# A ring of six places instead of four between VectorE, ScalarE and GpSimd, in a vision tower with a product-key expert layer

## The chip, the cores and the metric

One core of one Trainium2 chip runs the whole program in one launch. The metric is the device time in microseconds (us), median of the runs; smaller is better. Engines are named as in the profile: PE (TensorE matmuls), PEld (its weight loads), DVE (VectorE), ACT (ScalarE), POOL (GpSimd) and SP (SyncE, which issues the DMAs).

## The reference, cut to what matters

The input is 64 images of 96 x 96, cut into 36 patches each: 2304 tokens of 256 features. A token embedding, a gated scan and an MLP come first; they take the first third of the time and are not touched. The last layer is the one that matters here:

```python
q = jnp.einsum('bnd,de->bne', x, w_q)              # then normalised over all tokens
sim = jnp.einsum('pbnhd,hkpd->pbnhk', q, keys)     # 16 groups of 64 similarities
sx, ix = jax.lax.top_k(sim[0], 8)
sy, iy = jax.lax.top_k(sim[1], 8)
...                                                # 64 pair sums per head, the best 8 picked
scores, pk = jax.lax.top_k(all_scores, 8)
h = gelu_new(jnp.einsum('bnd,bnhkd->bnhk', x, down_embed[indices]))
h = jax.nn.softmax(scores, axis=-1) * h
out = jnp.einsum('bnhk,bnhkd->bnd', h, up_embed[indices])
```

Each token picks 8 experts of 4096 in each of 8 heads.

## The kernel before

Nothing is gathered. The 2304 tokens are worked through in nine blocks (`i`) of 256 tokens, each block in two tiles (`r` = 0 and 1, `T = 2 * i + r`) of 128. The 4096 experts are a grid of 128 x 32. For every block PE multiplies the tokens by the whole down table (`down`, L835) and ACT applies the gelu (`gelus`, L646), which leaves an activation for every expert and token in `acts`. For each tile DVE picks the experts and builds one-hot rows from the picks (`hots`, L1292 to L1314); PE turns these into a dense matrix of weights, 128 x 32 for each token (`spread`, L933). Activation times weight is the product, and PE multiplies the products by the whole up table (`up`, L946).

The change sits at the product. For one tile there are eight chunks of 128 x 512, and each chunk goes through three engines:

- `products` (L1316, the instruction at L1323) on DVE: activation from SBUF times weight from PSUM, written as 32 bit into a place of `ring`.
- `product_parts` (L650, L655) on ACT: the place is copied as 16 bit, the upper part.
- `product_rests` (L531, L536) on POOL: place minus upper part, written as 16 bit, the lower part. This is the last reader of the place.

The ring has four places of 128 x 512 in 32 bit. Semaphore `s_lo` counts POOL's rests; PE adds `RING` to it once at the start (L890), so that the first products find free places, and `up` waits for eight rests of its tile on top of that (L942). Product `ch` waits for two things (L1320 and L1321): its part of the weights from `spread`, and the rest that frees its place.

```python
dve.wait_ge(s_g, (2 * i + r) * 8 + ch + 1)
dve.wait_ge(s_lo, (2 * i + r) * 8 + ch + 1)
```

`spread` works in four units of 64 matmuls, two chunks each, into four PSUM banks. Unit `u` waits for the products that empty its banks (L927): unit 2 for products 0 and 1, unit 3 for products 2 and 3.

The order of each engine's work is written out by hand and unrolled over the blocks; semaphores tie the engines together. In a middle block DVE runs: eight products of tile r = 0; `hots` of the tile r = 1; `final` (L1332); eight products of tile r = 1; then `choices` for the two tiles of the next block, which is `top_keys` (L1224 to L1235), `top_pairs` (L1242 to L1263) and `experts` for its first tile, `top_keys` for its second tile, `weights`, `top_pairs` and `experts`, and `hots` of the first tile. PE runs: the four units of `spread` for r = 0 with pieces of the last block's `up` between them, the rest of that `up` with the first tile's similarities (`sim`, L909), the four units for r = 1 with pieces of `down` between them, `up` for r = 0 with the second tile's similarities, and the rest of the next block's `down`. ACT copies each half of the similarities from PSUM (`copy_sims`, L634), and `top_keys` waits for these copies. POOL runs the sixteen rests, then for each tile the softmax exponentials (L518, and the power at L521), and a feature split (L528).

In the last block there are no choices; `up` for both tiles ends the program.

Of the kernel before, what the change touches and what calls it, by code (L numbers as in the profile page):

```python
# [15 lines left out]
P = 128  # L16
# [20 lines left out]
FOLD_AT, SIM_AT, TURN_FIRST, GATE = 7, 14, 7, 8  # L37
SHIFT, GROUP = 4, 4
GROUPS = EB // GROUP
RING = 4  # L40
AHEAD = 8
BQ = EB // 2
PAIRS = P // 2
# [46 lines left out]
def vit_tower_kernel(nc, t):  # L90
    ctx = ExitStack()
    with ctx:
# [3 lines left out]
        def sb(name, shape, dt=F32):  # L96
            return ctx.enter_context(nc.sbuf_tensor(name, shape, dt))
# [17 lines left out]
        def carve(*shape, dt=F32):  # L115
            n = int(np.prod(shape)) // (1 if dt == F32 else 2)
            v = arena[:, at[0]:at[0] + n]
            at[0] += n
            assert at[0] <= ARENA, at[0]
            if dt != F32:  # L120
                v = v.bitcast(dt)
            if len(shape) == 2:
                v = v.rearrange("p (a b) -> p a b", a=shape[0])
            elif len(shape) == 3:
                v = v.rearrange("p (a b c) -> p a b c", a=shape[0], b=shape[1])
            elif len(shape) == 4:
                v = v.rearrange("p (a b c d) -> p a b c d", a=shape[0], b=shape[1], c=shape[2])
            return v
# [38 lines left out]
        up_parts = carve(EB, 2, DIM, dt=F16)  # L167
        feat_parts = [carve(2, DC * GT, dt=F16)]
        res_row = [carve(DIM)]
        ring = carve(RING, 512)  # L170
        assert at[0] <= acts_at
        at[0] = acts_at
        acts = carve(2, EB, GT)
# [75 lines left out]
        at_a, at_b, wt_hi = turned[:, 0], turned[:, 1], turned[:, 2]  # L249
        wt_lo = sb("wt_lo", [P, PAIRS, 2], F16)  # L250

        up_store = nc.dram_tensor("up_parts_dram", (P, EB, 2, DIM), F16, kind="Internal").ap()

# [185 lines left out]
        def _(pool):  # L440
# [90 lines left out]
            def product_rests(i, par, r):  # L531

                for ch in range(8):
                    pool.wait_ge(s_hi, (2 * i + r) * 8 + ch + 1)
                    at = r * P + ch % 2 * PAIRS + ch // 2 * UNIT
                    pool.tensor_tensor(act_parts[:, par, :, at:at + 16, 1],  # L536
                                       ring[:, ch % RING, :].rearrange("p (b t) -> p b t", t=16),
                                       act_parts[:, par, :, at:at + 16, 0], ALU.subtract).then_inc(s_lo, 1)

            def block_rests(i, par):  # L540
                product_rests(i, par, 0)
                product_rests(i, par, 1)
                exps_step(2 * i + 2)
                if i + 2 < NBLK:
                    split_features(i + 2, feat_parts[par], par)
                exps_step(2 * i + 3)
# [4 lines left out]
            for i in range(NBLK - 1):  # L551
                block_rests(i, i % 2)
            product_rests(NBLK - 1, 0, 0)
            product_rests(NBLK - 1, 0, 1)

        @block.scalar
        def _(act):
# [91 lines left out]
            def product_parts(i, par, r, first, end):  # L650

                for ch in range(first, end):
                    act.wait_ge(s_gf, (2 * i + r) * 8 + ch + 1 + 4)
                    at = r * P + ch % 2 * PAIRS + ch // 2 * UNIT
                    nc.scalar.activation(act_parts[:, par, :, at:at + 16, 0],  # L655
                                         ring[:, ch % RING, :].rearrange("p (b t) -> p b t", t=16),
                                         ACT.Copy).then_inc(s_hi, 1)

# [19 lines left out]
            copy_turned(0)  # L679
            gelus(1, 1, TURN_FIRST, BQ)  # L680
            product_parts(0, 0, 0, 0, 4)
            copy_turned(1)
            product_parts(0, 0, 0, 4, 8)
            copy_sims(2, True)
            product_parts(0, 0, 1, 0, 8)
            copy_sims(3, True)
            split_features(feat_parts[0], 0, 32)
# [29 lines left out]
        def _(pe):  # L717
# [171 lines left out]
            pe.sem_inc(s_of, 2)  # L889
            pe.sem_inc(s_lo, RING)  # L890

# [47 lines left out]
            def up(i, par, r, first, end):  # L939

                if first == 0:
                    pe.wait_ge(s_lo, (2 * i + r) * 8 + 8 + RING)  # L942
                    pe.wait_ge(s_of, 2 * i + r + 2)
# [79 lines left out]
        def _(dve):  # L1023
            V = nc.vector
# [14 lines left out]
            with dve.Fori(0, HALVES) as hf:  # L1039
# [40 lines left out]
                for kind, k in ROW_STEPS:  # L1080
# [10 lines left out]
                    elif kind == "G":  # L1091

                        dve.wait_ge(s_outf, hf * OUT_USES + OUT_USE[kind, k] + 3 * DC + OB)
                        a, b, c = gates[:, 0], gates[:, 1], gates[:, 2]
# [221 lines left out]
            def products(i, par, r):  # L1316

                dve.wait_ge(s_a, 16 * i + 16 + 2)
                for ch in range(PAIRS // 8):
                    dve.wait_ge(s_g, (2 * i + r) * 8 + ch + 1)  # L1320
                    dve.wait_ge(s_lo, (2 * i + r) * 8 + ch + 1)  # L1321
                    at = r * P + ch % 2 * PAIRS + ch // 2 * UNIT
                    V.scalar_tensor_tensor(out=ring[:, ch % RING, :].rearrange("p (b t) -> p b t", t=16),  # L1323
                                           in0=acts[:, par, :, at:at + 16], scalar=prod_scale[:, 0:1],
                                           in1=ps[:, 2 + ch % 4, :].rearrange("p (t b) -> p b t", b=EB),
                                           op0=ALU.mult, op1=ALU.mult).then_inc(s_gf, 1)
# [39 lines left out]
            experts(1, lk)  # L1366
            weights(1, 1, lk)
            products(0, 0, 0)
            hots(1, lk)
            products(0, 0, 1)  # L1370
            choices(0, lk)
            pre = start_chain + n[0]

            def full_block(i, par, lk):
                products(i, par, 0)
                hots(2 * i + 1, lk)
                final(i - 1, 1)
                products(i, par, 1)
                choices(i, lk)
# [72 lines left out]
```

## Time and profile before

| | us |
|---|---|
| median of 3 runs (931.26 to 936.39) | 935.16 |
| the profiled execution | 932.1 |
| its span | 930.3 |
| PE busy (89% of the span) | 825.8 |
| DVE busy (77%) | 713.2 |
| POOL busy (51%) | 472.6 |
| ACT busy (35%) | 328.4 |
| all 144 products on DVE | 102.7 |
| all 144 upper parts on ACT | 104.9 |
| all 144 rests on POOL | 230.0 |

A row of the profile names a line of the kernel, its engine, the operation, output and input by the program's names, the shape, and the count. A row of the timeline begins with the start and the duration in us, counted from the start of the span; consecutive instructions of a line are merged, and then the duration runs from the first start to the last end. What stands in brackets is how long the engine sat idle before it, and what ended that. An engine can also be slow inside an instruction: a duration far above that of the same shape elsewhere is a wait that no bracket shows. `arena` is one large SBUF tensor in which most others are carved, the ring too.

### The profile page before, as it was taken

What the parts mean: (1) busy time and instruction counts of PE and PEld (TensorE: products, weight loads), DVE (VectorE), ACT (ScalarE), POOL (GpSimd) and SP (SyncE); (2) the same over time, 40 slices, a digit from 0 to 9 for tenths busy, and PEclk for the clock granted to TensorE, in tenths of its full rate; (3) what the DMA queues carried; (4) which work ended last, traced back from release to release, by engine and by line L of the source; (5) the groups of instructions that cost most, each with busy time, mean ns of one, the idle gap of its engine ahead of it and who ended that gap; (6) DMA issues with size and microseconds to landing.
All of it is one profiled execution on the core that took longest, in us unless ns stands there. A gap on an engine that the chain in (4) does not pass through costs nothing.

```text
span 930.3 us, 23194 instructions
## 1 busy us (share of the span) xinstructions
PE 825.8 (89%) x9504; PEld 651.4 (70%) x9504; DVE 713.2 (77%) x2361; ACT 328.4 (35%) x549; POOL 472.6 (51%) x247
## 2 busy tenths in 40 slices
PE   7989999989999795555998989989989989999878
PEld 5747788657789474334786777777877877777767
DVE  2766764586744567898898898998988988989980
ACT  0342311452221254312344353454353443534530
POOL 0122231142121046767777676857777776768572
PEclk9999999999999897686998999999999999989989
DMA  9900119300010400000000000100000000000000
GB/s 355 396 2 1 51 40 392 115 0 17 34 52 1 193 12 2 1 12 2 25 13 2 25 12 8 30 2 25 13 2 25 13 2 25 12 8 19 2 13 13
DMA packets 14258, 45.85 MB, mean 49 GB/s; under 512 B 1872, under 2 KB 10704, under 8 KB 12624
## 3 DMA queue, kind: packets, MB, share of 16 engines
q1 hardware_dynamic: 13152, 44.05, 12.5%
q8 instruction: 71, 1.16, 0.5%
q10 hardware_dynamic: 1008, 0.42, 0.2%
q14 instruction: 27, 0.22, 0.1%
HBM read 33.19 MB, written 11.27 MB: 48 GB/s over the span
## 4 chain that ended last, share of the span: by engine, by line
DVE 46%; PE 31%; POOL 11%; issue 9%; ACT 3%; DVEq 0%; POOLq 0%; ACTq 0%
PE ps L783 10%; DVE arena L1312 9%; POOL arena L536 9%; PE ps L801 7%; DVE top_i L1231 5%; DVE top_v L1224 3%; DVE arena L1311 3%; DVE arena L1313 3%; PE ps L835 3%; DVE pick L1246 3%; DVE arena L1314 2%; PE ps L946 2%; DVE arena L1323 2%; DVE score L1242 2%; DVE arena L1226 2%
## 5 line engine op out<-in xcount | busy, mean ns | idle before, releaser
L536 POOL TENSOR_TENSOR arena<-arena 128x512 f16<-128x512 f32 x144 | 230.0, 1644 | 100.8 <-ACT arena L655 100.8
L946 PE MATMUL ps<-arena 128*128 128x256 f16 x1728 | 206.6, 279 | 0.7 <-DVE arena L1332 0.7
L835 PE MATMUL ps<-arena 128*128 128x256 f16 x1728 | 197.0, 273 | 0.9 <-issue 0.8
L946 PEld LDWEIGHTS ps<-arena 128*128 128x128 f16 x1728 | 169.1, 100 | 30.8 <-issue 8.9
L835 PEld LDWEIGHTS ps<-arena 128*128 128x128 f16 x1728 | 166.7, 98 | 26.1 <-issue 6.5
L521 POOL TENSOR_TENSOR exps<-row_exp,exps_in 128x56 f32<-128x56 f32 x18 | 166.9, 9274 | 1.4
L655 ACT ACTIVATE arena<-arena 128x512 f16<-128x512 f32 x144 | 104.9, 780 | 110.6 <-DVE arena L1323 110.1
L1323 DVE SCALAR_TENSOR_TENSOR arena<-arena,prod_scale,ps 128x512 f32<-128x512 f32 x144 | 102.7, 745 | 42.8 <-POOL arena L536 21.8
L646 ACT ACTIVATE arena<-ps,act_scale 128x512 f32<-128x512 f32 x144 | 98.7, 686 | 91.4 <-PE ps L835 91.1
L933 PE MATMUL ps<-arena 64*128 64x32 f16 x4608 | 72.0, 178 | 59.1 <-DVE arena L1314 52.7
L933 PEld LDWEIGHTS ps<-arena 64*128 64x128 f16 x4608 | 64.4, 96 | 81.9 <-DVE arena L1314 62.1
L783 PE MATMUL ps<-arena 128*128 128x384 f32 x336 | 111.4, 487 | 4.3 <-ACT arena L589 4.3
L464 POOL TENSOR_TENSOR rstd<-var_eps,neg_half 128x3 f32<-128x3 f32 x24 | 20.5, 852 | 184.3 <-DVE var_eps L1059 184.3
L783 PEld LDWEIGHTS ps<-arena 128*128 128x128 f32 x336 | 62.6, 190 | 47.1 <-ACT arena L589 6.8
L1312 DVE TENSOR_TENSOR arena<-iota_row,turned 128x8192 f16<-128x8192 f16 x18 | 88.3, 4904 | 0.6
L634 ACT ACTIVATE arena<-ps 128x512 f32<-128x512 f32 x36 | 21.5, 597 | 170.1 <-PE ps L909 170.1
L909 PE MATMUL ps<-w_sim,feat 128*128 128x512 f32 x144 | 70.9, 617 | 0.0
L801 PE MATMUL ps<-arena 128*128 128x256 f32 x288 | 63.7, 381 | 1.5 <-ACT arena L612 1.1
L801 PEld LDWEIGHTS ps<-arena 128*128 128x128 f32 x288 | 54.2, 190 | 9.9 <-ACT arena L612 1.5
L518 POOL TENSOR_TENSOR exps_in<-score 128x56 f32<-128x56 f32 x18 | 5.0, 278 | 105.4 <-DVE spare L1029 105.4
L1231 DVE FIND_INDEX8 top_i<-top_v,arena 128x8 uint16<-128x64 f32 x288 | 56.3, 216 | 0.0
L762 PE MATMUL ps<-arena 128*128 128x256 f32 x216 | 49.3, 390 | 4.3 <-DMA arena<-in_patches 4.3
(137 smaller groups left out, 908.5 us busy)
## 6 DMA issues: line engine op xcount, KB each, us to landing
arena<-in_patches SPq DMA_DIRECT2D x4, 1152.0 KB, 13.8
arena<-in_up SPq DMA_DIRECT2D x1, 4096.0 KB, 28.5
up_parts_dram<-arena SPq DMA_DIRECT2D x1, 4096.0 KB, 12.0
arena<-in_down SPq DMA_DIRECT2D x1, 4096.0 KB, 12.9
arena<-up_parts_dram SPq DMA_DIRECT2D x1, 4096.0 KB, 12.3
arena<-in_patches SPq DMA_DIRECT2D x6, 384.0 KB, 15.5
resid_dram<-arena SPq DMA_DIRECT2D x6, 384.0 KB, 2.3
feat_dram<-arena SPq DMA_DIRECT2D x6, 384.0 KB, 2.8
```

The costliest lines, as they stand in the source:

```text
L521: pool.tensor_tensor(exps[:, :].rearrange("p (h k) -> p h k", h=HEADS)[:, :, 1:TOPK], row_exp[:, 0:HEADS * (TOPK - 1)].rearrange("p (h k) ...
L536: pool.tensor_tensor(act_parts[:, par, :, at:at + 16, 1], ring[:, ch % RING, :].rearrange("p (b t) -> p b t", t=16), act_parts[:, par, :, ...
L646: nc.scalar.activation(acts[:, par, 2 * q:2 * q + 2, :], ps[:, q % 2, :].rearrange("p (b n) -> p b n", b=2), ACT.Gelu_apprx_tanh, scale=ac ...
L655: nc.scalar.activation(act_parts[:, par, :, at:at + 16, 0], ring[:, ch % RING, :].rearrange("p (b t) -> p b t", t=16), ACT.Copy).then_inc( ...
L783: ins = nc.tensor.matmul(out_slot(OUT_USE[kind, k] + n), w, cols[:, n_c % 2, c, :], start=(c == 0), stop=(c == DC - 1))
L801: ins = nc.tensor.matmul(row_slot(j), hidden[:, n, j * P:(j + 1) * P], w_mlp2[:, n, :], start=(n == 0), stop=(n == HC - 1))
L835: ins = nc.tensor.matmul(ps[:, q % 2, b * GT:(b + 1) * GT], down_parts[:, 2 * q + b, w, c * EA:(c + 1) * EA], parts[:, x, c * GT:(c + 1) * ...
L933: ins = nc.tensor.matmul(ps[:, 2 + u % 2 * 2 + m, p * EB:(p + 1) * EB], hot_a[p0:p0 + PAIRS, tt, :], part[p0:p0 + PAIRS, tt, :], start=(n ...
L946: ins = nc.tensor.matmul(ps[:, 7, r * DIM:(r + 1) * DIM], act_parts[:, par, b, r * P:(r + 1) * P, x], up_parts[:, b, w, :], start=(b == 0 ...
L1231: ins = V.max_index(top_i[:, h, :], top_v[:, h, :], sims[:, h * NKEYS:(h + 1) * NKEYS])
L1312: V.tensor_tensor(pairwise(hot_a), places_row(EA), of_pick(at_a, EA), ALU.is_equal)
L1323: V.scalar_tensor_tensor(out=ring[:, ch % RING, :].rearrange("p (b t) -> p b t", t=16), in0=acts[:, par, :, at:at + 16], scalar=prod_scale ...
```

## The change

The ring gets six places. Four stay where they were, two lie in a new SBUF tensor. The chunks of all tiles now go round the ring one after the other, chunk number modulo six, instead of each tile's chunk modulo four. `RING` is six, so PE's first addition to `s_lo` and the wait of `up` rise with it; product `n` (counted over all tiles) waits for rest `n - 6` instead of `n - 4`.

```diff
-RING = 4
+RING, RING_MORE = 6, 2
...
-        ring = carve(RING, 512)
+        ring_first = carve(RING - RING_MORE, 512)
...
+        ring_more = sb("ring_more", [P, RING_MORE, 512])
+        ring = [ring_first[:, k, :] for k in range(RING - RING_MORE)] + [ring_more[:, k, :] for k in range(RING_MORE)]
+
+        def ring_slot(i, r, ch):
+            return ring[((2 * i + r) * 8 + ch) % RING].rearrange("p (b t) -> p b t", t=16)
...
-                                       ring[:, ch % RING, :].rearrange("p (b t) -> p b t", t=16),
+                                       ring_slot(i, r, ch),
                                        act_parts[:, par, :, at:at + 16, 0], ALU.subtract).then_inc(s_lo, 1)
...
-                                         ring[:, ch % RING, :].rearrange("p (b t) -> p b t", t=16),
+                                         ring_slot(i, r, ch),
                                          ACT.Copy).then_inc(s_hi, 1)
...
-                    V.scalar_tensor_tensor(out=ring[:, ch % RING, :].rearrange("p (b t) -> p b t", t=16),
+                    V.scalar_tensor_tensor(out=ring_slot(i, r, ch),
                                            in0=acts[:, par, :, at:at + 16], scalar=prod_scale[:, 0:1],
```

## Rows read from the trace of the kernel before

**Rows 1.** The chain of waits that ended last, by engine (the page).

```profile
DVE 46%; PE 31%; POOL 11%; issue 9%; ACT 3%; DVEq 0%; POOLq 0%; ACTq 0%
```

**Rows 2.** Waits: engine and line, waited for whom, total us, times, longest.

```profile
DVE arena L1323 <- POOL arena L536: 21.8, 49, 0.5
```

**Rows 3.** Timeline of DVE, second stage (r = 1) of block 5: some products, pair sums.

```profile
711.26 0.75 DVE L1323 SCALAR_TENSOR_TENSOR arena<-arena,prod_scale,ps 128x512 f32<-128x512 f32 x1 [0.32 <-POOL arena L536]
...
714.98 0.75 DVE L1323 SCALAR_TENSOR_TENSOR arena<-arena,prod_scale,ps 128x512 f32<-128x512 f32 x1 [0.50 <-POOL arena L536]
...
717.81 1.34 DVE L1226 TENSOR_TENSOR arena<-top_v 128x512 f32<-128x512 f32 x1
```

**Rows 4.** Timeline of POOL: eight rests of r = 0 and of r = 1, block 5.

```profile
689.54 15.22 POOL L536 TENSOR_TENSOR arena<-arena 128x512 f16<-128x512 f32 x8 [6.52 <-ACT arena L655]
709.86 10.43 POOL L536 TENSOR_TENSOR arena<-arena 128x512 f16<-128x512 f32 x8 [5.09 <-ACT arena L655]
```

**Rows 5.** Timeline of DVE, block 5: products 4, 5 and 7 of r = 0, then hots.

```profile
691.63 1.40 DVE L1323 SCALAR_TENSOR_TENSOR arena<-arena,prod_scale,ps 128x512 f32<-128x512 f32 x2 [0.96 <-PE ps L933]
...
694.69 0.75 DVE L1323 SCALAR_TENSOR_TENSOR arena<-arena,prod_scale,ps 128x512 f32<-128x512 f32 x1 [0.50 <-POOL arena L536]
695.35 0.62 DVE L1297 TENSOR_TENSOR wt_lo<-arena,turned 128x128 f16<-128x128 f32 x1
695.90 2.30 DVE L1311 TENSOR_TENSOR arena<-iota_row,turned 128x2048 f16<-128x2048 f16 x1
698.23 5.38 DVE L1312 TENSOR_TENSOR arena<-iota_row,turned 128x8192 f16<-128x8192 f16 x1
703.54 2.31 DVE L1313 TENSOR_TENSOR arena<-arena,turned 128x2048 f16<-128x2048 f16 x1
705.88 1.22 DVE L1314 TENSOR_TENSOR arena<-arena,wt_lo 128x2048 f16<-128x2048 f16 x1
```

**Rows 6.** Groups by shape, DVE, 670 to 687 us: L1311 when POOL runs no rest.

```profile
L1311 DVE TENSOR_TENSOR arena<-iota_row,turned 128x2048 f16<-128x2048 f16 x1 | 1.2, 1217 | 0.0
```

**Rows 7.** All rests and all products: duration in ns, minimum/median/maximum.

```profile
L536 POOL TENSOR_TENSOR arena<-arena x144: 1257/1299/5485, 367.5 to 911.0; 128x512 f16<-128x512 f32 x144
...
L1323 DVE SCALAR_TENSOR_TENSOR arena<-arena,prod_scale,ps x144: 737/746/750, 365.9 to 907.5; 128x512 f32<-128x512 f32 x144
```

**Rows 8.** Timeline of PE: ends of unit 3 of spread, r = 1, blocks 5 and 1.

```profile
712.96 0.19 PE L933 MATMUL ps<-arena 64*128 64x32 f16 x2 [0.86 <-issue]
...
455.74 0.19 PE L933 MATMUL ps<-arena 64*128 64x32 f16 x2 [0.27 <-issue]
```

**Rows 9.** Timeline of ACT: second tile's second copy of similarities, blocks 5, 1 and 0.

```profile
727.97 0.60 ACT L634 ACTIVATE arena<-ps 128x512 f32<-128x512 f32 x1 [6.58 <-PE ps L909]
...
470.75 0.60 ACT L634 ACTIVATE arena<-ps 128x512 f32<-128x512 f32 x1 [6.58 <-PE ps L909]
...
407.84 0.60 ACT L634 ACTIVATE arena<-ps 128x512 f32<-128x512 f32 x1 [2.27 <-PE ps L909]
```

**Rows 10.** Timeline of DVE: second tile's top_keys begins, blocks 5, 1 and 0.

```profile
729.30 0.22 DVE L1224 MAX8 top_v<-arena 128x8 f32<-128x64 f32 x1
...
472.66 0.22 DVE L1224 MAX8 top_v<-arena 128x8 f32<-128x64 f32 x1
...
408.48 0.22 DVE L1224 MAX8 top_v<-arena 128x8 f32<-128x64 f32 x1 [1.17 <-issue]
```

**Rows 11.** Timeline of PE, block 0: unit 3 of spread, r = 0.

```profile
368.68 1.04 PE L933 MATMUL ps<-arena 64*128 64x32 f16 x64 [0.28 <-DVE arena L1323]
```

**Rows 12.** Timeline of POOL, block 0: the first three rests of r = 0.

```profile
367.53 3.78 POOL L536 TENSOR_TENSOR arena<-arena 128x512 f16<-128x512 f32 x3 [2.42 <-ACT arena L655]
```

**Rows 13.** Timeline of PE, block 5: the first unit of spread, r = 1.

```profile
707.17 0.97 PE L933 MATMUL ps<-arena 64*128 64x32 f16 x64 [0.77 <-DVE arena L1314]
```

**Rows 14.** Stretches of block 5: us, busy us of PE, PEld, DVE, ACT, POOL, then clock, DMA.

```profile
687.00:708.00 21.00, 20.23 (x429) 15.79 (x421) 18.16 (x17) 7.98 (x14) 15.22 (x8) 0.92 0.01 3
708.00:751.00 43.00, 39.06 (x507) 32.61 (x500) 40.07 (x193) 19.49 (x31) 30.65 (x13) 1.00 0.07 20
```

## The prediction

> **What bounds the kernel now.** I read the chain of waits first. DVE holds 46% of it, PE 31%, POOL 11% [rows 1]; POOL stands there though it is busy for half of the span only, so somewhere DVE waits for it. The waits say where: 49 products sat idle for a rest of POOL, 21.8 us in all, never over 0.5 us at a time [rows 2]. That is the most that taking these waits away can give by itself, and it is what the change aims at.
>
> Next the timelines of one middle block, stage by stage (a block has two stages of products, r = 0 and r = 1). In the second stage the waits stand one behind another: product 4 starts at 711.26, product 7 at 714.98, 1.24 us apart, while a product takes 0.75 [rows 3]. POOL's eight rests take 10.43 us there, 1.3 each without a gap [rows 4]. So with four places DVE is drawn along at POOL's pace.
>
> In the first stage the same eight rests take 15.22 us, again without a gap [rows 4]. There DVE goes from the products straight into `hots`, and the waits sit inside the instructions: L1311 takes 2.30 and L1313 2.31 us [rows 5], where the same shape takes 1.22 while POOL runs no rest [rows 6]; a rest takes 1.3 us and up to 5.49 [rows 7]. DVE and POOL take turns: a DVE instruction with two SBUF inputs waits about 1.08 us for the rest that is running, and the next rest then waits until that instruction is through. L1297, L1311, L1312 and L1313 go in turn with the last four rests; L1314 finds POOL done and takes its plain 1.22 [rows 5].
>
> **The change, part by part.** No instruction comes or goes on any engine, no DMA is moved, and no queue is passed. The two new places have the shape of the old ones; the 144 products all lie between 737 and 750 ns whichever of the four places they write [rows 7], so I cost the new addresses at nothing. What changes is that products 4 and 5 of a tile no longer wait for rests 0 and 1 of it, and products 6 and 7 wait for rests 0 and 1 instead of 2 and 3.
>
> *Second stage (r = 1).* What is late next is `spread`: products 6 and 7 need its unit 3, which ends in block 5 at 712.96 + 0.19 = 713.15, after a gap of 0.86 us in PE's issue [rows 8]. Two products follow 0.66 us apart (the pair in [rows 5] takes 1.40, one 0.75), so product 7 would end near 713.2 + 0.66 + 0.75 = 714.6, where it ends at 714.98 + 0.75 = 715.73 now [rows 3]: 1.1 us earlier. In block 1 the gap is 0.27 [rows 8], so the gain there is 0.6 more, 1.7. In `choices`, though, DVE soon meets another wait that is covered now: the second tile's `top_keys` needs the second copy of its similarities. In block 5 this copy ends at 727.97 + 0.60 = 728.57 [rows 9], and `top_keys` starts at 729.30 [rows 10]: 0.73 us of slack. In block 1 it is 472.66 - 471.35 = 1.31 us [rows 9, 10]. These are the least and the most of blocks 1 to 7. The copy hangs on PE, which runs from `spread` through `up` to these similarities with no wait for the ring, so it comes no earlier. Block 0 shows what DVE does when it does wait: it starts 0.04 us behind the copy (408.48 against 407.84 + 0.60) [rows 9, 10]. The gain of a block is thus capped at its slack less 0.04: 0.69 in block 5, 1.27 in block 1, about 0.98 in the mean. Seven blocks make 6.9 us. Block 0 has no slack, so nothing; the last block has no `choices` and ends on PE's `up`, so nothing there either. One cost inside: L1226 waits for one rest now (1.34 us [rows 3]); asked for earlier it can meet a rest just begun and wait up to 0.6 more. The wait for the copy covers most of that.
>
> *First stage (r = 0).* Product 5 ends at 691.63 + 1.40 = 693.03 [rows 5], so product 7 could end at 694.4 at best instead of 695.44: up to 1.0 us. I take **none** of it. From the first rest to the start of L1314 POOL and DVE hand the same resource to each other without a pause. If DVE asks for it one rest earlier, four rests instead of three stand between the start of L1311 and the start of L1314, and `hots` ends where it ended. The order of turns changes, the sum of the work doesn't. Only where DVE asks so early that a rest is still left when L1314 has run is anything won, and that rest's 1.08 us then. Block 0 is such a case: unit 3 of `spread` ends at 368.68 + 1.04 = 369.72 [rows 11], product 7 could end at 371.2, just when the third rest does (367.53 + 3.78 = 371.31) [rows 12], so five rests are left for five DVE instructions. That gives between 0 and 1.1 us, as the PE work behind it follows or not; I take 0.5.
>
> The Trainium skill's page SBUF — State Buffer, section "Who interferes with whom", speaks against this change in the same place: VectorE's second port pair and GpSimd's are one, locked for a whole instruction, and the one that comes second blocks until the first is through. The rows' 2.30 against 1.22 agree [rows 5, 6]. By that rule the first stages return nothing and the sum below stands; without it they would return up to 0.77 us each, the first rival.
>
> *Sum:* 6.9 + 0.5 = 7.4 us. The profiled execution took 932.1 us, so 924.7 for it. It lies 3.1 us below the median of the three runs; from that median, 935.2 - 7.4 = **927.8 us**, 0.8% less. About 0.5% (4.7 us) is what a measurement of this kernel can tell from no change.
>
> **The rivals.**
>
> *The first stage pays as well.* If the turns go otherwise (two DVE instructions in a row, a rest left for the end), `hots` of the second tile ends earlier. PE then limits it: it stands idle for 0.77 us before that stage [rows 13]. Eight tiles by 0.77 are 6.2 us more: 13.6 us, 921.6. Against it speaks that in [rows 5] no DVE instruction gets past a waiting rest. Chance 0.12.
>
> *The port charges one more turn than the products' lead is worth.* One more rest is outstanding when `hots` begins, L1314 too waits for one, and `hots` ends 1.08 us later than now, in each of nine: 9.7 lost against 7.4 won, 2.3 slower, 937.5. Against it: a resource that is never idle can't finish later by being asked earlier. It decides if a pause opens between rests and `hots`. Chance 0.13.
>
> *The low clock moves into the second stage (slower).* PE's granted clock is 0.92 in the first stage of block 5 and 1.00 after it [rows 14]; the 0.08 of 21 us is a spell at the lower level (1.2 instead of 2.4 GHz) that costs some 1.7 us of work, in a stage where PE isn't the bound. With DVE earlier, PE idles less ahead of the first stage, and the spell could come later. If it fell between `spread` and the second tile's similarities, the copy would come 1.7 us later; less the mean slack of 1.0 that is 0.7 a block, 4.9 us in seven, against 0.5 won: 4.4 slower, 939.6. It decides from 1.0 us of delay on. For it: the second stage's gain hangs on that very copy. Against it: a shorter idle stretch should rather make the spell shorter. Chance 0.07.
>
> That the change has no effect on the ring at all can't be: unit 3 of `spread` is done 2.6 us before product 7 ends [rows 3, 8].
>
> **How the numbers follow.** The forecast has 0.68. Its own range is 925 to 931: the second stages between seven times 0.69 (4.8) and seven times 1.27 (8.9), block 0 from 0 to 1.1, so 4.8 to 10.0 less. With the first rival it makes 0.80, so the range runs from 920.5 (the rival's 921.6 less a little scatter of the runs) to 934.0 (the lower bound of the forecast, 930.4, with the scatter of the three runs on top). Faster by over 0.5%: nine tenths of the forecast and the first rival, 0.73. Within: the rest of the forecast and most of the second rival, 0.19. Slower: the third rival and a little of the second, 0.08.
>
> **What the next profile would show.** Right: products waiting for POOL all but gone (21.8 us before); products 6 and 7 of the second stage released by PE at unit 3; `top_keys` of the second tile now idle for ACT's copy, about 0.4 us in seven blocks; in the first stage products end earlier, more of `hots` waits for rests (L1314 among it, where four were left), and L1314 ends as long after the first product as before; blocks about 1.0 us shorter. Wrong: if L1314 ends earlier in the first stage, the port was not the bound there; if it ends about 1 us later, the second rival holds; if the copies come later after PE's first unit, the third. If the second tile's `top_keys` starts without a wait for the copy, a slack was mis-sized.

## The result and the profile after

The changed kernel takes 922.11 us (median of 4 runs, 920.67 to 923.28), the kernel before 934.15 us (4 runs, 931.26 to 936.39). The ratio is 0.9872, 95% interval 0.9839 to 0.9905: 12.0 us less, where 7.4 were forecast. The profiled execution took 922.5 us, its span is 920.7 us.

In the kernel after, lines from `products` on have moved by six: L1323 is L1329, L536 is L542, L1224 is L1230, L1297 and L1311 to L1314 are L1303 and L1317 to L1320. First the chain of waits by engine, as in [rows 1], then what the waits say of products and POOL, as in [rows 2].

```profile
DVE 46%; PE 39%; issue 9%; POOL 3%; ACT 2%; DVEq 0%; POOLq 0%; ACTq 0%
```

```profile
DVE arena L1329 <- POOL arena L542: 1.2, 1, 1.2
```

POOL has gone from 11% of the chain to 3%, PE from 31% to 39%. Of 49 waits of 21.8 us, one is left, and that one is not really POOL's: it stands before product 0 of block 0's second stage, which needs a rest that ended long before. In the kernel before this product waits 1.18 us too, there put down to PE's `spread`.

The second stage (r = 1) of block 5, timeline of DVE, to be held against [rows 3, 10]:

```profile
701.41 1.41 DVE L1329 SCALAR_TENSOR_TENSOR ring_more<-arena,prod_scale,ps 128x512 f32<-128x512 f32 x2 [0.72 <-issue]
702.74 2.72 DVE L1329 SCALAR_TENSOR_TENSOR arena<-arena,prod_scale,ps 128x512 f32<-128x512 f32 x4
705.87 1.41 DVE L1329 SCALAR_TENSOR_TENSOR ring_more<-arena,prod_scale,ps 128x512 f32<-128x512 f32 x2 [0.42 <-PE ps L939]
...
709.35 1.79 DVE L1232 TENSOR_TENSOR arena<-top_v 128x512 f32<-128x512 f32 x1
...
721.29 0.22 DVE L1230 MAX8 top_v<-arena 128x8 f32<-128x64 f32 x1
```

Six products run without a wait. The last two wait for PE, whose unit 3 of `spread` ends here (timeline of PE, as in [rows 8]):

```profile
705.65 0.19 PE L939 MATMUL ps<-arena 64*128 64x32 f16 x2 [0.36 <-issue]
```

And the second copy of the second tile's similarities ends at 720.65 + 0.60 = 721.25, 0.04 us ahead of `top_keys` at 721.29 (timeline of ACT, as in [rows 9]):

```profile
720.65 0.60 ACT L640 ACTIVATE arena<-ps 128x512 f32<-128x512 f32 x1 [6.58 <-PE ps L915]
```

Products end 1.6 us earlier after product 0 than before (707.28 - 701.41 = 5.87, against 7.51), `top_keys` starts 1.2 us earlier (19.88 against 21.08). In all of blocks 1 to 7 it starts 0.04 to 0.05 us behind its copy; in the kernel before it had 0.74 to 1.32 us of slack.

Such a start is a wait only where DVE stands idle before it. In block 5 it doesn't; in block 2 (product 0 at 513.75) it does, 0.72 us (DVE, then ACT):

```profile
521.57 0.69 DVE L1232 TENSOR_TENSOR arena<-top_v 128x512 f32<-128x512 f32 x1
...
533.50 0.22 DVE L1230 MAX8 top_v<-arena 128x8 f32<-128x64 f32 x1 [0.72 <-issue]
```

```profile
532.86 0.60 ACT L640 ACTIVATE arena<-ps 128x512 f32<-128x512 f32 x1 [6.58 <-PE ps L915]
```

The pair sums (L1232) make the difference: 0.69 us in block 2, 1.79 in block 5. They go in turn with POOL's rests, so their end moves in steps of about 1.2 us. With the second stages on four places they end 10.9 us after product 0 in each of blocks 1 to 7; now they end 9.7 us after it in blocks 1, 4, 5 and 7, and 8.5 in blocks 2, 3 and 6. From their end DVE took 10.15 us to `top_keys` in the kernel before. From 9.7 that makes 19.85, and the copies end at 19.87 in the mean. So in four blocks the turns with POOL (the shared port of the prediction) and the copy hold DVE at nearly the same time (0 to 0.46 us idle), and in three the copy alone does (0.61 to 0.72 us). The mean of all seven is 0.38 us.

The first stage (r = 0) of block 5, DVE and then two of POOL's rests, to be held against [rows 5]:

```profile
686.44 1.41 DVE L1329 SCALAR_TENSOR_TENSOR arena<-arena,prod_scale,ps 128x512 f32<-128x512 f32 x2 [0.70 <-PE ps L939]
687.76 0.47 DVE L1303 TENSOR_TENSOR wt_lo<-arena,turned 128x128 f16<-128x128 f32 x1
688.15 2.30 DVE L1317 TENSOR_TENSOR arena<-iota_row,turned 128x2048 f16<-128x2048 f16 x1
690.49 5.38 DVE L1318 TENSOR_TENSOR arena<-iota_row,turned 128x8192 f16<-128x8192 f16 x1
695.79 2.30 DVE L1319 TENSOR_TENSOR arena<-arena,turned 128x2048 f16<-128x2048 f16 x1
698.12 2.18 DVE L1320 TENSOR_TENSOR arena<-arena,wt_lo 128x2048 f16<-128x2048 f16 x1
```

```profile
689.32 2.26 POOL L542 TENSOR_TENSOR arena<-arena 128x512 f16<-128x512 f32 x1
...
696.96 2.25 POOL L542 TENSOR_TENSOR arena<-arena 128x512 f16<-128x512 f32 x1
```

Products end 6.4 us after product 0 (681.40) instead of 7.5, but now L1320 too waits for a rest: 2.18 us where L1314 took 1.22. `hots` ends at 700.30, 18.9 us after product 0; in the kernel before it was 19.2. Of 1.1 us of lead, 0.3 arrive.

The table gathers such readings: us from product 0 of one stage to product 0 of the next, from the timeline of DVE, with the means of blocks 1 to 7. "Start" is product 0 of block 0, "end" is from product 0 of the last block's second stage to the end. All thirteen profiled executions are in it.

| kernel | start | block 0, first | block 0, second | first stage | second stage | end |
|---|---|---|---|---|---|---|
| before | 365.9 | 20.28 | 45.09 | 20.30 | 43.86 | 29.6 |
| before, again | 369.0 | 20.32 | 44.38 | 20.29 | 43.88 | 29.3 |
| before, again | 365.7 | 20.29 | 45.06 | 20.29 | 43.88 | 29.3 |
| after | 368.7 | 18.79 | 43.42 | 20.02 | 42.67 | 30.5 |
| after, again | 368.8 | 18.81 | 43.54 | 20.03 | 42.64 | 30.4 |
| after, again | 368.8 | 18.80 | 43.44 | 20.07 | 42.69 | 30.5 |
| second_only | 366.0 | 20.29 | 43.24 | 20.29 | 43.07 | 30.0 |
| first_only | 367.9 | 18.79 | 45.24 | 20.19 | 43.96 | 29.6 |
| ring5 | 365.9 | 20.02 | 45.57 | 20.13 | 42.78 | 30.4 |
| early6 | 368.1 | 18.79 | 43.82 | 20.07 | 42.59 | 30.6 |
| early4 | 365.7 | 20.31 | 43.86 | 20.29 | 43.85 | 30.1 |
| short4 | 368.0 | 16.79 | 44.41 | 19.61 | 44.01 | 31.2 |
| short6 | 366.2 | 15.80 | 44.65 | 19.26 | 43.01 | 28.5 |

Between the two profiled executions the seven second stages of blocks 1 to 7 give 7 x 1.19 = 8.3 us, their first stages 7 x 0.27 = 1.9, block 0 gives 1.49 + 1.67 = 3.2: 13.4 in all. Against it stand a start that was 2.8 us later, ahead of anything that the ring touches, and an end 0.9 us longer; that makes the span's 9.6 us. The start differs between executions of the kernel before as well (365.7 to 369.0).

### The profile page after: what moved, and what is told of

The parts are those of the page before. It is cut to its first block, busy times and chain, and to the rows that moved or that the text cites. A ratio compares the mean times of both kernels' runs of the same rounds, so it can differ in the third digit from the quotient of the medians.

```text
span 920.7 us, 23162 instructions
## 1 busy us (share of the span) xinstructions
PE 825.1 (90%) x9472; PEld 651.7 (71%) x9504; DVE 717.2 (78%) x2361; ACT 322.4 (35%) x549; POOL 482.0 (52%) x247
## 4 chain that ended last, share of the span: by engine, by line
DVE 46%; PE 39%; issue 9%; POOL 3%; ACT 2%; DVEq 0%; POOLq 0%; ACTq 0%
PE ps L789 10%; DVE arena L1318 9%; PE ps L807 7%; PE ps L939 6%; DVE top_i L1237 5%; PE ps L841 4%; PE ps L952 4%; DVE top_v L1230 4%; DVE arena L1317 3%; DVE arena L1319 3%; DVE arena L1320 3%; DVE pick L1252 3%; DVE score L1248 2%; POOL arena L542 2%; PE ps L768 2%
## 5 line engine op out<-in xcount | busy, mean ns | idle before, releaser
L542 POOL TENSOR_TENSOR arena<-arena 128x512 f16<-128x512 f32 x96 | 157.1, 1671 | 55.8 <-ACT arena L661 55.8
L542 POOL TENSOR_TENSOR arena<-ring_more,arena 128x512 f16<-128x512 f32 x48 | 83.9, 1772 | 32.6 <-ACT arena L661 32.6
L915 PE MATMUL ps<-w_sim,feat 128*128 128x512 f32 x144 | 74.6, 644 | 9.3 <-DVE arena L1213 6.5
L661 ACT ACTIVATE arena<-arena 128x512 f16<-128x512 f32 x96 | 67.4, 780 | 43.9 <-DVE arena L1329 43.6
L1329 DVE SCALAR_TENSOR_TENSOR arena<-arena,prod_scale,ps 128x512 f32<-128x512 f32 x96 | 66.6, 744 | 14.5 <-PE ps L939 7.9
L807 PE MATMUL ps<-arena 128*128 128x256 f32 x288 | 63.7, 382 | 1.5 <-ACT arena L618 1.1
```

The source lines that it names most:

```text
L542: pool.tensor_tensor(act_parts[:, par, :, at:at + 16, 1], ring_slot(i, r, ch), act_parts[:, par, :, at:at + 16, 0], ALU.subtract).then_inc ...
L661: nc.scalar.activation(act_parts[:, par, :, at:at + 16, 0], ring_slot(i, r, ch), ACT.Copy).then_inc(s_hi, 1)
L807: ins = nc.tensor.matmul(row_slot(j), hidden[:, n, j * P:(j + 1) * P], w_mlp2[:, n, :], start=(n == 0), stop=(n == HC - 1))
L915: ins = nc.tensor.matmul(ps[:, 6, :], feat2[:, par, c, r * P:(r + 1) * P], w_sim[:, c, n * 512:(n + 1) * 512], start=False, stop=(c == DC ...
```

## The experiments

Two theories stood. **A:** the forecast's account with corrected sizes: second stages give what the copy lets through, first stages 0.27 us each because the port is shared, block 0's first stage one rest more. **B:** the first stages give nothing by themselves, and their shares come from the new timing elsewhere.

**second_only:** the first stages wait as with four places.

```diff
-                    dve.wait_ge(s_lo, (2 * i + r) * 8 + ch + 1)
+                    dve.wait_ge(s_lo, (2 * i + r) * 8 + ch + 1 + (2 if r == 0 else 0))
```

> Six places, but each product of a first stage (r = 0) waits for the rest four before it, as in the kernel before; the second stages (r = 1) are as in the change. Theory A (the gain is mostly the second stages'; the first stages give 0.27 us a tile, and block 0 one rest more): first products of r = 0 and r = 1 of one block are 20.3 us apart again (20.0 in the change), the second stages keep their 1.2 us a block, the time is about 3 us above the change, some 925 us, ratio to before near 0.990. Theory B (the first stages give nothing by themselves; what they seemed to give comes from elsewhere in the new timing): the time of the change, 922 us, 0.987, with 20.0 us kept.

Measured 926.84 us, ratio 0.9932 (0.9913 to 0.9951). The first stages are back at 20.29, the second stages of six of the seven blocks at 42.6 to 42.8. A's place is right and B falls: without the shorter wait the first stages give nothing. A's time is missed by 2 us, and its 0.990 lies outside the interval. In the trace one block stands out: from product 0 of its second stage to the next takes 45.5. Stretches of 20 us from just after product 0 of second stages, blocks 3, 4 and 5, columns as in [rows 14]:

```profile
577.00:597.00 20.00, 19.66 (x272) 15.55 (x267) 19.30 (x106) 8.09 (x13) 17.15 (x10) 1.00 0.09 28
640.00:660.00 20.00, 18.99 (x243) 14.44 (x244) 17.30 (x95) 6.20 (x10) 17.26 (x10) 0.91 0.09 27
705.00:725.00 20.00, 19.60 (x319) 15.64 (x315) 19.26 (x102) 7.76 (x12) 16.44 (x10) 1.00 0.10 29
```

In block 4 TensorE's granted clock was at its lower level (1.2 instead of 2.4 GHz) for part of the second stage. The copy ended 22.1 us after product 0 instead of 19.7 to 20.1, and DVE waited for it:

```profile
660.88 0.22 DVE L1230 MAX8 top_v<-arena 128x8 f32<-128x64 f32 x1 [1.41 <-issue]
```

That is the prediction's third rival, in one block of this execution, and its price there: 2.8 us. Whether the other runs are 2 us over A's time for the same reason isn't shown.

**first_only:** the same edit with `r == 1`, so the second stages wait as with four places.

> The other half: six places, but each product of a second stage (r = 1) waits for the rest four before it; the first stages are as in the change. Theory A: first to second stage 20.0 us in blocks 1 to 7, about 1.1 to 1.4 us won once in block 0, second to next first stage as before (43.9 us); 3 us less than before, about 931 us, ratio 0.9965. Theory B: no change, 934 us, ratio 1.000. If the first stages paid like the second (0.77 us each), it would be 0.993.

Measured 932.39 us, ratio 0.9978 (0.9963 to 0.9993): A's 0.9965 is inside, B's 1.000 and the 0.993 are not. Block 0's first stage took 18.79. The seven others show what decides: `hots` ended 18.89 to 18.98 us after product 0 in blocks 3, 4 and 5, where products were done 6.29 to 6.71 us after product 0, and 19.16 to 19.19 in blocks 1, 2, 6 and 7, where they were done after 6.72 to 7.11. By their ratios the two halves won 2.1 and 6.4 us of 933.6, together 8.4 of the change's 12.0. The three intervals reach 0.15 to 0.33% to either side, some 1.4 to 3.1 us each, so the gap of 3.6 us may be chance; whether it is stays open.

**ring5:** five places.

```diff
-RING, RING_MORE = 6, 2
+RING, RING_MORE = 5, 1
```

> Five places. Theory A: in the second stage product 7 then ends about 6.3 us after product 0 (5.4 to 6.4 with six, 7.5 with four), and the second tile's top_keys, which needs the copy of the similarities, starts within 0.1 us of where it does with six: blocks 1 to 7 gain as much as with six. Block 0's first stage does not leave a rest behind and loses 1.1 us against six. About 923.5 us, ratio 0.9885. Rival (each place returns its own share, the copy is no cap): half of the gain of six, ratio 0.9935.

Measured 925.02 us, ratio 0.9910 (0.9892 to 0.9929). Both figures miss: A's 0.9885 lies just below the interval, the rival's 0.9935 above it. The trace speaks against the rival: products of the second stages end 6.29 us after product 0 (5.90 with six), and yet `top_keys` starts at 20.01 against 19.91, in six of seven blocks 0.04 to 0.05 us behind its copy; the second stages take 42.78 against 42.67. The fifth place does nearly all that two do in the second stages of blocks 1 to 7. But this is the port's doing more than the copy's. The pair sums end 9.7 us after product 0 in all seven blocks, one step ahead of the kernel before, and DVE idles for the copy 0.7 us in the seven together, against 2.7 with six places. Block 5, product 0 at 703.13:

```profile
711.58 1.24 DVE L1232 TENSOR_TENSOR arena<-top_v 128x512 f32<-128x512 f32 x1
```

Much of the rest is block 0: its first stage took 20.02 (A had 1.1 us lost, it was 1.2), and its second 45.57, which A did not have.

**early6:** six places, similarities earlier on PE, `final` later on DVE.

```diff
-                up(i, par, 0, 0, 16)
+                up(i, par, 0, 0, 8)
                 sim(i + 1, other, 1, 0)
-                up(i, par, 0, 16, EB)
+                up(i, par, 0, 8, 24)
                 sim(i + 1, other, 1, 1)
+                up(i, par, 0, 24, EB)
...
-                final(i, 0)
                 experts(0, lk)
                 top_keys(2 * i + 3, lk)
+                final(i, 0)
```

> Six places; PE does the second tile's similarities 8 and 24 steps into up instead of 16 and 32, and DVE does the first tile's final after the second tile's top_keys instead of ahead of it. Theory A (the copy of the similarities is what holds the second stage's gain back): the copy comes about 2.7 us earlier, the second tile's top_keys no longer waits, and its start follows product 7's end by 13.1 to 13.6 us; 0.2 to 0.6 us a block over the change, 1 to 4 us in all, about 920 us, ratio 0.985. Rival (something else sets top_keys, for instance DVE's own chain): the time of the change, 922 us, 0.987.

Measured 920.25 us, ratio 0.9851 (0.9832 to 0.9870). The copy came 2.5 us earlier, and `top_keys` started 1.7 to 2.3 us behind it, so the wait is gone. In block 5 the copy (ACT) ends at 718.90, `top_keys` (DVE, here L1231) starts at 720.89:

```profile
718.30 0.60 ACT L640 ACTIVATE arena<-ps 128x512 f32<-128x512 f32 x1 [6.58 <-PE ps L915]
```

```profile
701.45 1.40 DVE L1330 SCALAR_TENSOR_TENSOR ring_more<-arena,prod_scale,ps 128x512 f32<-128x512 f32 x2 [0.72 <-issue]
...
720.89 0.22 DVE L1231 MAX8 top_v<-arena 128x8 f32<-128x64 f32 x1
```

But the second stages got only 0.08 us shorter (42.59 against 42.67), not 0.2 to 0.6: `top_keys` comes 0.47 us earlier, of which 0.38 is `final`, now behind it. With the copy out of the way the port is left. Here products end 5.8 us after product 0 or later in all seven blocks, and the pair sums at 9.7 in each, never at 8.5. So the copy did hold DVE, as A says; without it the port does, 0.1 us earlier. By time this is the fastest version run; its interval and the change's overlap, so that it beats the change isn't shown.

**early4:** the same new order with four places.

> Four places, with the order of early6 (second tile's similarities earlier on PE, final later on DVE). Theory A (with four places the copy of the similarities is no cap; products 4 to 7 wait for POOL): nothing to win, 934 us, ratio 1.000, second tile's top_keys 21.05 us after product 0 as before. Rival (the new order is faster by itself): the same 2 us less as between early6 and the change, 0.998 or below, with top_keys earlier.

Measured 935.14 us, ratio 1.0003 (0.9987 to 1.0019). As A has it, an earlier copy is worth nothing with four places; the stages keep 20.29 and 43.85. One number missed: `top_keys` starts at 20.68, not 21.05, again only because `final` now stands behind it.

**short4** and **short6:** four and six places; rests 4 to 7 of first stages treat one row of sixteen instead of 32, so most of their lower parts are left out.

```diff
+                    nb = 1 if r == 0 and ch >= 4 else EB
-                    pool.tensor_tensor(act_parts[:, par, :, at:at + 16, 1],
+                    pool.tensor_tensor(act_parts[:, par, 0:nb, at:at + 16, 1],
```

> Four places; in each first stage rests 4 to 7 treat one row of 16 in place of 32 rows (the lower parts of the other rows are left out), so that POOL asks for next to nothing while hots runs. Theory A (the port is what keeps the first stage's lead): products still end 7.5 us after product 0, hots then takes its plain time, L1311 and L1313 1.2 us each, and L1314 ends near 15.8 instead of 19.2 us after product 0. The next stage is then set by PE and comes only some 0.8 us earlier.

> Six places with the same short rests 4 to 7 in first stages. Theory A: products end 6.4 to 6.7 us after product 0, and with no rests in the way the whole lead reaches hots: L1314 ends 0.7 to 1.1 us earlier than with four places and short rests, near 14.9 us. If the lead is lost for another reason than the rests (rival), L1314 ends within 0.3 us of that kernel, as in the full kernels (18.9 to 19.2 us).

Block 5 in short4, then in short6, timeline of DVE, `hots` of the first stage (product 0 stands at 683.55 and at 676.48):

```profile
691.00 0.28 DVE L1298 TENSOR_TENSOR wt_lo<-arena,turned 128x128 f16<-128x128 f32 x1
691.20 1.22 DVE L1312 TENSOR_TENSOR arena<-iota_row,turned 128x2048 f16<-128x2048 f16 x1
...
698.05 1.22 DVE L1315 TENSOR_TENSOR arena<-arena,wt_lo 128x2048 f16<-128x2048 f16 x1
```

```profile
682.26 1.06 DVE L1304 TENSOR_TENSOR wt_lo<-arena,turned 128x128 f16<-128x128 f32 x1
683.24 1.23 DVE L1318 TENSOR_TENSOR arena<-iota_row,turned 128x2048 f16<-128x2048 f16 x1
...
690.13 1.23 DVE L1321 TENSOR_TENSOR arena<-arena,wt_lo 128x2048 f16<-128x2048 f16 x1
```

While POOL's rests are short, these instructions take their plain 1.22 us, and `hots` ends 15.7 us after product 0 with four places and 14.9 with six: 0.87 us of lead arrive, where in the full kernels it is 0.28. Not the whole lead arrives: in block 5 products end 1.7 us earlier, and L1304 then takes 1.06 us where L1298 takes 0.28, as it waits for the fourth rest, which is a full one. Theory A's numbers hold (15.8, 14.9, 0.7 to 1.1), and the rests are shown to be what takes the lead away. Short rests alone are worth 3.5 us of `hots` (19.2 to 15.7), but only 0.7 us of a stage (20.30 to 19.61): PE sets the next stage then, as A had it. Each was executed once, 924.39 and 908.79 us.

**Repeats**, two more executions of either kernel, on the one question that A left: block 0's second stage.

> The kernel before once more, for block 0. Theory C (the 1.7 us that block 0's second stage gained came from where a spell of the low clock ended, and six places end it earlier): the spell that covers block 0's second stage ends 8.4 us after its product 0 again, the copy of the similarities comes at 22.2 us, 45.1 us from there to the next first stage. Rival D (where the spell ends is chance): it differs between executions of one kernel, and some have the change's 43.4 us.

> The changed kernel once more. Theory C: the spell ends 5.0 us after product 0 of block 0's second stage, the copy comes at 20.5 us, 43.4 us to the next stage. Rival D: not so in each execution. In both: blocks 1 to 7 gain 1.0 to 1.3 us in the second stage and 0.27 in the first, block 0's first stage 18.8 us.

> A third execution of the kernel before. Theory C: the spell of the low clock in block 0's second stage ends 8.4 us after its product 0, and 45.1 us pass to the next first stage; rival D: another number in some execution.

> A third execution of the changed kernel. Theory C: the spell in block 0's second stage ends 5.0 us after its product 0, and 43.4 us pass to the next first stage; rival D: another number in some execution. Blocks 1 to 7 as in the second execution.

The new executions took 934.3 and 931.7 us with four places, 922.4 and 922.6 with six. Block 0's second stage took 45.09, 44.38 and 45.06 with four places, with six 43.42, 43.54 and 43.44; in the records of the clock the low spell ended 8.3, 7.2 and 8.1 us after product 0 against 5.3, 5.2 and 5.3. That favours C, the ring as what ends the spell earlier. But early4, four places too, had 43.86 with the spell ending 4.8 us after product 0, and first_only and ring5, which have more places but products that wait in that stage, had 45.24 and 45.57. So the spell's end isn't tied to the ring alone; what ends it earlier stays open. In blocks 1 to 7 the second stages gained 0.8 to 1.5 us, a wider spread than expected, and the first stages 0.2 to 0.3 but for one that gained nothing; there products were done 6.71 us after product 0.

## Why the prediction was right, and where it was not

*The waits for POOL go.* 21.8 us became 1.2, and what is left there waits for `spread`, not for POOL. Right, and right that their sum is not the gain.

*Second stage: the copy of the similarities caps the gain.* Right in part. The copy held DVE up by 0.38 us a block in the mean, the 0.4 that the next profile was to show; an earlier copy takes this wait away (early6) and is worth nothing with four places (early4). But in four of the seven blocks the port held DVE to nearly the same time, and with five places it did so in most. The prediction named this cost, up to 0.6 us at L1226, and had most of it covered by the copy; that the two limits lie 0.1 us apart was luck. No run here takes both away. The term was 6.9 us, it measured 8.3. The size is off because the slack was read in one execution: the copies ended 20.05 us after product 0 there in the mean, but 19.89 and 19.88 in the two other executions of the same kernel, as unit 3 of `spread` ended 4.63, 4.48 and 4.47 us after product 0 in the mean. In the kernel after they ended at 19.87, 19.82 and 19.84 in three executions. With 21.07 - 19.85 - 0.04 = 1.18 a block the sum would have been 8.3.

*First stage: none of the lead arrives.* The mechanism is shown by second_only, short4 and short6. "None" was mis-sized: 0.27 us a block, 1.9 in blocks 1 to 7. The prediction took an earlier end of L1314 as a sign that the port is not the bound; that sign came, by 0.3 us, and short4 and short6 show that the port is the bound all the same. The statement that failed is that the order of turns changes and the sum of the work doesn't. Rests that run one behind another end 1.24 us apart (eight in 10.43 us with some 0.5 lost to L1226 [rows 4]); one that runs between two DVE instructions adds less: 2.26 us with 1.22 of them spent waiting, 1.0 of port. With the earlier products one rest more runs in between. In block 5 L1311 to L1314 took 707.10 - 695.90 = 11.20 us with three rests in turn, L1317 to L1320 take 700.30 - 688.15 = 12.15 with four: the fourth adds 0.95 for a start that is one step of 1.24 earlier, so 0.3 us are saved. In first_only it was won just where products were done before about 6.7 us, when the fourth rest ends.

*Block 0.* For its first stage up to 1.1 us were seen and 0.5 taken; it gave 1.49, more than the prediction allowed. A rest was indeed left behind when `hots` was through: in the kernel after, the last of that stage's rests ends at 382.97 + 4.49 = 387.46, and `hots` at 384.12 + 2.17 = 386.29 (DVE, then POOL).

```profile
384.12 2.17 DVE L1320 TENSOR_TENSOR arena<-arena,wt_lo 128x2048 f16<-128x2048 f16 x1
```

```profile
382.97 4.49 POOL L542 TENSOR_TENSOR arena<-arena 128x512 f16<-128x512 f32 x2
```

The size came out larger because the prediction priced the rest left behind at the 1.08 us that a DVE instruction waits for it. In the kernel before L1311 starts 373.84 - 365.91 = 7.93 us after product 0, now L1317 starts 374.15 - 368.69 = 5.46 us after it: 2.47 us, two steps of the rests. One rest more in turn takes 0.96 of them, and 1.5 are left (DVE, kernel before and kernel after):

```profile
373.84 2.29 DVE L1311 TENSOR_TENSOR arena<-iota_row,turned 128x2048 f16<-128x2048 f16 x1
```

```profile
374.15 2.31 DVE L1317 TENSOR_TENSOR arena<-iota_row,turned 128x2048 f16<-128x2048 f16 x1
```

For its second stage nothing was forecast, since it has no slack, and 1.7 us came. That step was wrong: the copy's time was taken as given there. It came at 20.56 us after product 0 instead of 22.24, with the low spell ending 3 us earlier; why the spell ended earlier stays open.

*The rivals.* The first stage did not pay 0.77 us a block. The port did not charge more than it returned. The low clock did fall between `spread` and the copy in one block of second_only and, with 0.6 and 1.0 us lost, in one each of first_only and short4; in none of the three traces of the change in blocks 1 to 7. At the end of the program it does cost: the last second stage to the end takes 30.4 to 30.5 us in three executions against 29.3 to 29.6. Stretches that begin with the low spell there, kernel after and kernel before:

```profile
887.70:908.00 20.30, 17.09 (x359) 14.56 (x360) 7.55 (x12) 5.49 (x8) 9.94 (x8) 0.75 0.05 15
```

```profile
899.70:920.00 20.30, 18.36 (x381) 16.07 (x381) 6.44 (x10) 5.90 (x8) 9.94 (x8) 0.83 0.07 22
```

The 0.08 between them is 1.6 us of PE's work at the full clock over 20.3 us, in a part of the program where PE is the bound; 0.8 to 1.3 us of it show in the end. The other traces go the same way: the further the low clock reaches into this stage, the longer the end (to 0.1 us), from 28.5 us where there is none (short6) over 30.1 us where it lasts to 7.0 us after product 0 (early4, four places) to 31.2 where it lasts to 9.0 (short4). The forecast had this mechanism as a rival only, and not in this place.

*The sum.* 7.4 us were forecast, 12.0 measured. Of the difference in the traces (13.4 - 7.4 = 6.0) block 0 has 2.7, the first stages 1.9, the second stages 1.4; start and end took some of it back. The gain lies outside the forecast's own 4.8 to 10.0 us, and 922.1 below its 925 to 931. The whole range holds it because it was stretched down to the first rival's 921.6, and that rival's mechanism did not come about: that part was luck.

## What to carry to other kernels

When a ring between engines is made longer, follow the gain to the next thing that the freed engine waits for, and take its slack from several executions: here five places bring nearly all that six do in most blocks, because a copy made from TensorE's work and the turns at the port become the limit, at nearly the same time. Where two engines share a port, an earlier start of one returns little as long as the other's backlog must pass through the same port; count what is left in the queue, not when it begins. A wait that an engine shows inside its instructions, as a duration above the plain one, is as real as the idle time in front of them.

## What the runs showed of the hardware

A rest behind a VectorE instruction takes 1.0 us of the port where rests in a row take 1.24 each. So a lead arrives in steps: the pair sums of second stages end 10.9, 9.7 or 8.5 us after product 0.

The Trainium skill's page SBUF — State Buffer, section "Who interferes with whom", has a VectorE instruction with two SBUF inputs contend with a GpSimd instruction that reads SBUF, and the one that issues first hold the shared port pair for its whole instruction. For the rests the traces agree (2.30 us against 1.22). For the power they don't: it runs 9.28 us on POOL in the kernel before, from 724.15 on, with both inputs in SBUF, and the pair sums inside that time took their plain 0.69 us (timelines of POOL and DVE):

```profile
724.15 9.28 POOL L521 TENSOR_TENSOR exps<-row_exp,exps_in 128x56 f32<-128x56 f32 x1
```

```profile
731.46 0.69 DVE L1226 TENSOR_TENSOR arena<-top_v 128x512 f32<-128x512 f32 x1
```

A spell of the lower TensorE clock ahead of the copy cost 2.8 us in one block (granted clock 0.91 over 20 us). Where such spells fall changed with the kernel; in block 0's second stage the spell ended 7.2 us after product 0 in one execution of the kernel before and 8.3 us in another.
